# Other durations for TensorE's matmuls in the model that orders a linear-attention layer's instructions

**Profile.** One profiled execution on the slowest core, in us unless ns is written; L12 is line 12 of the kernel. 1 busy time (PEld: TensorE's weight loads), 2 busy tenths in 40 slices (PEclk: granted clock), 3 DMA queues, 4 the chain that ended last, 5 costly groups with the idle time before them and its releaser, 6 DMA issues.

```text
span 1229.6 us, 33733 instructions; the slowest of 8 cores (1224.4 to 1229.6 us)
## 1 busy us (share of the span) xinstructions
PE 914.2 (74%) x13571; PEld 837.8 (68%) x13571; DVE 689.9 (56%) x1514; ACT 493.1 (40%) x991; POOL 160.2 (13%) x139
## 2 busy tenths in 40 slices
PE   1428887877887877778787778878777787877775
PEld 1417776766776767777686677767677776866775
DVE  5225555566555556655555665555566555556653
ACT  2134433444444344443434444343444434344341
POOL 1201110011111001111100111110011111001110
PEclk9758889899988898998989898898989989898996
DMA  9871011010001001100100110000011001001000
GB/s 168 128 117 36 19 37 36 19 36 35 34 22 36 23 32 36 36 25 30 36 24 31 36 36 21 34 36 25 30 35 37 27 28 36 26 29 36 19 13 24
DMA packets 15144, 46.77 MB, mean 38 GB/s; under 512 B 1424, under 2 KB 1424, under 8 KB 14992
## 3 DMA queue, kind: packets, MB, share of 16 engines
q1 hardware_dynamic: 9504, 33.62, 7.6%
q0 software_dynamic: 5488, 11.01, 5.9%
HBM read 38.86 MB, written 16.78 MB: 45 GB/s over the span
## 4 chain that ended last, share of the span: by engine, by line
PE 29%; DVE 29%; issue 22%; ACT 11%; DMA 6%; DVEq 1%; POOL 1%; POOLq 0%; ACTq 0%
PE att L472 7%; PE pjA L472 6%; PE pjB L472 6%; PE pjC L472 6%; DVE junkV L380 4%; DVE x L682 4%; DVE Asb L604 4%; DVE outb L698 3%; DMA wk<-wkT 3%; PE ptr L424 3%; ACT qT L451 2%; DVE ln L417 2%; ACT kev L486 2%; DMA wf<-wfT 2%; ACT YT L670 2%
## 5 line engine op out<-in xcount | busy, mean ns | idle before, releaser
L502 POOL TENSOR_TENSOR rA<-qev,tabS_s 128x512 bf16<-128x512 bf16 x32 | 37.0, 1158 | 883.7 <-ACT qev L486 812.3
L472 PE MATMUL att<-wo,YT 128*128 128x128 bf16 x544 | 98.5, 258 | 7.7 <-ACT YT L670 7.7
L472 PE MATMUL pjC<-wo,YT 128*128 128x128 bf16 x480 | 86.6, 255 | 23.6 <-ACT YT L670 23.6
L472 PE MATMUL pjA<-wo,YT 128*128 128x128 bf16 x544 | 98.1, 257 | 6.6 <-ACT YT L670 6.6
L472 PE MATMUL pjB<-wo,YT 128*128 128x128 bf16 x480 | 86.8, 255 | 5.8 <-ACT YT L670 5.8
L472 PE MATMUL att<-wv,ln1T 128*128 128x128 bf16 x512 | 73.3, 236 | 20.1 <-ACT kev L486 13.1
L472 PE MATMUL pjC<-wv,ln1T 128*128 128x128 bf16 x512 | 70.8, 226 | 18.0 <-ACT kev L486 18.0
L472 PE MATMUL att<-wq,ln1T 128*128 128x128 bf16 x512 | 77.9, 230 | 5.6 <-DMA wq<-wqT 5.6
L472 PE MATMUL pjB<-wf,ln2T 128*128 128x128 bf16 x512 | 77.8, 225 | 0.8 <-ACT ln2T L430 0.8
L472 PE MATMUL pjB<-wv,ln1T 128*128 128x128 bf16 x512 | 66.7, 219 | 15.4 <-ACT kev L486 15.4
L472 PE MATMUL pjA<-wv,ln1T 128*128 128x128 bf16 x512 | 66.6, 221 | 15.2 <-ACT kev L486 15.2
(11 more groups left out here) (152 smaller groups left out, 3016.5 us busy)
## 6 DMA issues: line engine op xcount, KB each, us to landing
xs<-x SPq DMA_DIRECT2D x32, 512.0 KB, 4.0
out<-outb SPq DMA_DIRECT2D x32, 512.0 KB, 2.6
wq<-wqT POOLq DMA_DIRECT2D x1, 2048.0 KB, 21.7
wk<-wkT POOLq DMA_DIRECT2D x1, 2048.0 KB, 33.2
wv<-wvT POOLq DMA_DIRECT2D x1, 2048.0 KB, 46.7
wo<-woT POOLq DMA_DIRECT2D x1, 2048.0 KB, 18.8
wf<-wfT POOLq DMA_DIRECT2D x1, 2048.0 KB, 25.9
tabS_s<-tabS POOLq DMA_DIRECT2D x1, 256.0 KB, 27.6
```

The costliest lines, as they stand in the source:

```text
L472: s.add("tensor", lambda e, o=o, i=i, pj=pj, off=off, lsb=lsb, w_sb=w_sb: e.matmul(pj[:, off:off + 128], lsb[:, i * 128:(i + 1) * 128], w_ ...
L502: s.add("gpsimd", lambda e: e.tensor_tensor(out=rAv, in0=HI, in1=Sb, op=ALU.mult), reads=[src_res, "tabS"], writes=["rA"], tag=f"{tag}_rA")
```

**Starting point.**

| | before |
|---|---|
| time, median of 3 | 1230.82 us (1229.75 to 1231.44) |
| the profiled execution | 1231.35 us, its span 1229.6 us |
| spans of the 8 cores | 1224.4 to 1229.6 us |
| granted TensorE clock, mean of a core | 0.876 to 0.890 |
| TensorE busy (PE) | 914.2 us, 74% |
| TensorE weight load (PEld) | 837.8 us, 68% |
| VectorE busy (DVE) | 689.9 us, 56% |
| ScalarE busy (ACT) | 493.1 us, 40% |
| GpSimd busy (POOL) | 160.2 us, 13% |
| the chain that ended last | PE 29%, DVE 29%, issue 22%, ACT 11%, DMA 6% |

**Reference program.**

```python
def phi(x): return elu(x) + 1.0

def attn(x, Wq, Wk, Wv, Wo):                 # 16 heads of 64
    q, k, v = heads(x @ Wq.T), heads(x @ Wk.T), heads(x @ Wv.T)
    q, k = phi(rope(q)), phi(rope(k))
    def step(carry, qkv):                    # over the 4096 positions
        K_sum, KV = carry
        K_sum = K_sum + k_t
        KV = KV + k_t[..., :, None] * v_t[..., None, :]
        num = einsum('bhd,bhde->bhe', q_t, KV)
        den = maximum(einsum('bhd,bhd->bh', q_t, K_sum), 1e-6)
        return (K_sum, KV), num / den[..., None]
    Y = scan(step, ...)
    return Y @ Wo.T

x = x + attn(layernorm(x), Wq, Wk, Wv, Wo)
x = x + layernorm(x) @ sign(weight).T
```

**Patch.** Three groups of durations in the scheduler's model are changed; all others stay. The 320 matmuls per chunk of the five projections and the 16 of the scores go from 70 to 56 ns, the 16 of the state (`kv`) and the 32 of the output (`Yi`, `Yx`) from 70 to 32 ns. Mask and division get engine and duration as parameters whose values are those of before (VectorE, 700 ns). The rest adds print-outs, parameters with no effect at their values, and three DMA semaphores for ScalarE, which issues no DMA here. The recorded operations, their dependences, their banks and the instructions themselves are the same; what may differ is the order of each engine's instructions, and with it the semaphore waits.

```diff
+MMC = float(os.environ.get("MMC", 56))
+YMC = float(os.environ.get("YMC", 32))
+MASK_ENG = os.environ.get("MASK_ENG", "vector")
+MASK_COST = float(os.environ.get("MASK_COST", 700))
+YDIV_ENG = os.environ.get("YDIV_ENG", "vector")
+YDIV_COST = float(os.environ.get("YDIV_COST", 700))
...
                         start=(i == 0), stop=(i == 7)),
                         reads=[lresA if i < 4 else lresB, wres],
-                        writes=[pjres], tag=f"{tag}_o{o}i{i}")
+                        writes=[pjres], tag=f"{tag}_o{o}i{i}", cost=MMC)
...
-                        reads=[qTh(h), kTh(h)], writes=[abres], tag=f"A{c}_h{h}")
-                s.add("vector", lambda e, g=g, ab=ab: e.tensor_tensor(
+                        reads=[qTh(h), kTh(h)], writes=[abres], tag=f"A{c}_h{h}",
+                        cost=MMC)
+                s.add(MASK_ENG, lambda e, g=g, ab=ab: e.tensor_tensor(
...
-                    reads=[abres, "mask"], writes=[f"A{g}"], tag=f"mask{c}_g{g}")
+                    reads=[abres, "mask"], writes=[f"A{g}"], tag=f"mask{c}_g{g}",
+                    cost=MASK_COST)
...
-                        reads=[kphres, vres], writes=[f"kv{b}"], tag=f"kv{c}_h{h}")
+                        reads=[kphres, vres], writes=[f"kv{b}"], tag=f"kv{c}_h{h}",
+                        cost=YMC)
...
-                        reads=[f"A{h // 4}", vres], writes=[ybres], tag=f"Yi{c}_h{h}")
+                        reads=[f"A{h // 4}", vres], writes=[ybres], tag=f"Yi{c}_h{h}",
+                        cost=YMC)
...
-                        reads=[qTh(h), kvres_r], writes=[ybres], tag=f"Yx{c}_h{h}")
+                        reads=[qTh(h), kvres_r], writes=[ybres], tag=f"Yx{c}_h{h}",
+                        cost=YMC)
...
-                s.add("vector", lambda e, nh=nh, h0=h0, pyv=pyv: e.tensor_tensor(
+                s.add(YDIV_ENG, lambda e, nh=nh, h0=h0, pyv=pyv: e.tensor_tensor(
...
-                    reads=[ybres, f"r16b{p}"], writes=[f"Y{p}"], tag=f"ydiv{c}_p{p}")
+                    reads=[ybres, f"r16b{p}"], writes=[f"Y{p}"], tag=f"ydiv{c}_p{p}",
+                    cost=YDIV_COST)
```

More of the change, by code:

```diff
@@ L38 @@
                 "sync": 1500}
+    INFBUF = tuple(p for p in os.environ.get("SIM_INFBUF", "").split(",") if p)
     def add(self, engine, fn, reads=(), writes=(), dma=False, tag="", cost=None):
@@ L47, in add @@
         for r in writes:
+            if any(r.startswith(p) for p in self.INFBUF):
+                continue
             w = self.lastw.get(r)
@@ L132, in schedule @@
             hist = Counter(); hist_t = Counter()
+            path = []
             while cur is not None:
+                path.append(cur)
                 st = start_t[cur]
@@ L151, in schedule @@
                 print(f"  {k:24s} n={v:5d}  t={hist_t[k]/1000:.1f}us")
+            if os.environ.get('SIM_PATH'):
+                lo, hi = (int(x) for x in os.environ['SIM_PATH'].split(':'))
+                seg = list(reversed(path))[lo:hi]
+                prevt = None
+                for i in seg:
+                    st = done[i] - ops[i]["cost"]
+                    print(f"  path {st/1000:9.2f} {ops[i]['engine'][:3]} "
+                          f"{ops[i]['tag'] or '?'}")
         return order
@@ L304, in build_program @@
         bank_pool = [(att, "att"), (pjA, "pjA"), (pjB, "pjB"), (pjC, "pjC")]
+        for _f in range(int(os.environ.get("SIM_FAKEPOOL", 0))):
+            bank_pool.append((pjC, f"pjF{_f}"))
         bank_ctr = [0]
         def next_bank():
-            b = bank_pool[bank_ctr[0] % 4]
+            b = bank_pool[bank_ctr[0] % len(bank_pool)]
             bank_ctr[0] += 1
@@ L313, in build_program @@
         dsems = {(e, j): ec(nc.semaphore(f"dsem_{e}{j}"))
-                 for e in ("sync", "gpsimd") for j in range(3)}
+                 for e in ("sync", "gpsimd", "scalar") for j in range(3)}
         block = ec(nc.Block())
[L318 to L321, removed]
+        for wsb, wdram, name, weng in ((wq, wq_d, "wq", "gpsimd"),
+                                       (wk, wk_d, "wk", "gpsimd"),
+                                       (wv, wv_d, "wv", "gpsimd"),
+                                       (wo, wo_d, "wo", "gpsimd"),
+                                       (wf, wf_d, "wf", "gpsimd")):
+            s.add(weng,
                   lambda e, a=wsb, b=wdram: e.dma_start(
@@ L759, in emit_engine @@
                     instr.then_inc(sems[name], 1)
-            if name in ("sync", "gpsimd"):
+            if name in ("sync", "gpsimd", "scalar"):
                 nq = sum(1 for op in by_engine[name] if op["dma"])
```

**Effect.** New time over old: 0.9701, so faster.

The changed kernel took 1194.02 us (median) against 1230.92 us for the kernel before: 0.9701 of it, 95% interval 0.9689 to 0.9713, or 36.9 us less. The profiled execution took 1192.69 us, its span is 1190.9 us. All instructions and their numbers are the same; GpSimd's and the DMA queues' streams are too. TensorE, VectorE and ScalarE run in another order.

A forecast was written before the change was run, and what follows sets the result against it. Two stretches in turn bound a chunk: TensorE without a gap, then TensorE waiting on VectorE and ScalarE. An eighth of the q projection's move, 0.45 us x 31 chunks = 14 us, gave 1230.8 - 14 = 1217 us, range 1180 to 1258.

The forecast's parts named there:

- The move that the sum was made of: TensorE, each chunk: q projection (64 x 55 ns = 3.5 us) moves out of TensorE's gapless stretch into its later waits.
- two kinds of stretch: Each chunk: some 10 us of TensorE without a gap, VectorE idle; then TensorE waiting on VectorE and ScalarE chains.
- 3.6 us a chunk: TensorE's waits on the division, second layernorm's small operations and k's evacuation: 50.9 us in 500 us, 14 chunks.
- an eighth: Share expected of the 109 us gain if the q projection moved fully: about 0.45 us a chunk, 14 us in all.
- The reason given for a small gain: q projection needs the layernorm VectorE delivers only shortly before; the model's large VectorE durations stay as they are.
- The way to slower: Eight to sixteen matmuls ahead of the output projection's last; VectorE starts 0.9 us later a chunk: 1259 us; slower 0.34.
- 4.7 + 1.8 us: Less TensorE work a chunk in the model: 336 x 14 ns + 48 x 38 ns = 6.5 us, of about 35 us.

**Why the prediction was right in direction and wrong in size.**

The forecast was 1217 us, 14 us less; the kernel took 1194 us, 37 us less. That everything hung on whether a new order lets waits overlap better was right. The move that the sum was made of did not happen, so the right direction, forecast with a chance of 0.52, was luck as far as that sum goes.

**Main cause.** In each chunk VectorE stood still for 1.1 us ahead of a 0.2 us operation on the layernorm's reciprocal deviation, which ScalarE computes. The new order puts both additions of the FFN residual there, and TensorE's new order finishes the FFN projection in time for them. With these two additions put back behind that operation the changed kernel took 1227.95 us, so 34 of the 37 us are lost again. With the old VectorE order and only this move, beside the new TensorE and ScalarE orders, it took 1192.24 us, the whole gain. It takes both halves: the same move in the kernel before, with TensorE's old order, made it slower (1264.18 us), since the additions then waited 1.7 us a chunk for the projection; and the new TensorE and ScalarE orders with VectorE's old one gave 1228.22 us, 0.35% less than before. TensorE's and ScalarE's orders were exchanged together in all runs, so which of the two the move needs is read from the traces (the projection's last matmuls), not shown by a run.

**The bound.** The prediction saw two kinds of stretch, one of TensorE alone (10 us a chunk) and one in which TensorE waits on VectorE and ScalarE. Right. But it read the second by TensorE's list of waits, and took from it 3.6 us a chunk as what could be had. In that stretch VectorE sets the pace: in one chunk it was busy for 12.6 of the 14.8 us up to the end of `kphi` and for 8.5 of the 10.5 us behind it; the list to read was VectorE's, where one line, 15.5 us in 14 chunks (1.1 a chunk), was the gain. TensorE's list could not tell: in it one wait of 21 us in 500 fell to 3 and another, on VectorE's layernorm, rose from 3 to 21. The operation that ended VectorE's wait, `st_rstd`, even stood in a row that the prediction quoted, as a wait of TensorE.

**The move.** The prediction priced the q projection leaving the first stretch, 3.5 us a chunk at most, and took an eighth, 0.45 us a chunk, with no row behind the eighth. This is the step that failed. The q projection didn't move: it is still mixed with the output projection, in a stretch of 139 matmuls in both traces that went from 10.82 to 10.68 us. What changed was 0.69 us between the end of `kphi` (phi of k) and the last division and 0.40 us ahead of it: 1.2 us a chunk in all, 2.7 times what was priced. The reason given for a small gain was off as well: the layernorm that the q projection needs isn't late. Its last step in a chunk serves the chunk after the next (two buffers), by the recorded dependences; what its transposes stand behind in TensorE's stream is the transposes of the attention's output, in one shared bank. Whether q could be moved was not tried.

**The 0.40 us of the first stretch.** This stretch runs from the first residual to the end of `kphi`. Before, the multiplication `rC` of k ran beside GpSimd's on the same tile:

```profile
612.73 1.36 DVE L506 TENSOR_TENSOR rC<-kev,tabC_s 128x512 bf16<-128x512 bf16 x1
```

```profile
612.66 1.15 POOL L504 TENSOR_TENSOR rB<-kev,tabS_s 128x512 bf16<-128x512 bf16 x1
```

After, ScalarE evacuates the first half of k ahead of its two small operations, GpSimd starts sooner, and the layernorm's last step meets it instead:

```profile
631.86 1.35 DVE L441 TENSOR_SCALAR ln<-x,st_rstd,st_nmr 128x1024 bf16<-128x1024 f32 x1
...
633.13 0.41 DVE L530 TENSOR_TENSOR rC<-kev,tabC_s 128x512 bf16<-128x512 bf16 x1
```

```profile
631.51 1.15 POOL L528 TENSOR_TENSOR rB<-kev,tabS_s 128x512 bf16<-128x512 bf16 x1
```

`rC` fell from a median of 1.36 to 0.41 us, `ln<-x` rose from 0.81 to 1.35: 0.95 won, 0.54 lost, 0.41 net. This comes with TensorE's and ScalarE's new orders: in the run that kept VectorE's old order beside them `rC` took 0.41 us too. There the stretch won 0.35 us and the one of TensorE alone lost 0.28, so the time hardly moved: 1228.22 us. The Trainium skill, "SBUF — State Buffer", section "Who interferes with whom", says that VectorE with two SBUF inputs and GpSimd's reads lock each other out for whole instructions, and that the one that comes second waits; the rows of `rC`, which has two SBUF inputs, agree with it: begun 0.07 us behind a GpSimd instruction of 1.15 us, it took 0.95 us longer. So does the other order: before, GpSimd's `rA` began 0.39 us behind `ln<-x` and took 1.43 us instead of 1.16. But `ln<-x` reads one large tile and not two, which that sentence doesn't cover; that it took 0.54 us longer beside GpSimd is what the rows show.

**The way to slower.** The prediction feared that a model with a faster TensorE would delay the output projection where the clock is low. Its price, 1259 us, lay 1 us outside its own range. The granted clock did fall, from 0.884 to 0.831 on the core whose rows are shown, yet the kernel got faster: it fell between the end of `kphi` and the last division (0.90 to 0.71), where TensorE is not what the time waits for, and stayed at 0.77 in the stretch of TensorE alone, where it is.

**The part of the change that did it.** The 56 ns for the wide matmuls; with the narrow ones left at 70 ns the kernel took 1197.58 us, a ratio of 0.9725 (0.9684 to 0.9766) that can't be told from that of the whole change. The narrow ones alone were not run. Recomputed with the kernel's own `schedule()`, 70 and 32 ns leave VectorE's small operation ahead of both additions, as before. The prediction had summed both, 4.7 + 1.8 us, and not parted them.

**What to carry to other kernels.**

When a change alters the order alone, list the waits of the engine that has no slack in each stretch, and ask for each wait which ready work could stand ahead of it; here one 0.2 us operation put ahead of 1.4 us of other work cost 34 of 1231 us. A move on one engine pays only with the producer's order to match: the same two additions moved forward gained 3% with the new orders of TensorE and ScalarE and lost 2.7% with the old ones. The distances between starts that the trace shows (55 to 56 ns) are the durations to try in a scheduler's model, since they decide which of two projections is finished first; that nearer to the trace means faster isn't shown, as 56 ns is the one value that was run beside 70.

**What the runs showed of the hardware.**

With TensorE's order held, a longer wait of VectorE cost twice here. In three pairs that differ in VectorE's order alone, the stretch of TensorE alone also grew, with 139 matmuls in it each time: 10.68 us at a granted clock of 0.77 to 11.08 at 0.74, with the additions put back; 10.82 at 0.77 to 11.23 at 0.73, with only the additions moved in the kernel before; and to 11.3 at 0.73 with the whole new VectorE order on the old others (mean of 13 chunks ahead of 712 us, see below). It is no rule across TensorE's orders: the kernel before has the wait of 1.1 us and the changed one hasn't, and that stretch is at 0.77 in both. Why the clock differs was not tried. In the first 4 us of that stretch matmuls of the changed kernel start 107 ns apart (a granted clock of 0.50, the lower of the two levels):

```profile
652.05 0.31 PE L496 MATMUL pjC<-wo,YT 128*128 128x128 bf16 x1
652.15 0.31 PE L496 MATMUL att<-wo,YT 128*128 128x128 bf16 x1
652.26 0.31 PE L496 MATMUL pjC<-wo,YT 128*128 128x128 bf16 x1
```

The Trainium skill, "TensorE: Matmul & The Clock Gate", section "Wait — 56ns, not 53.3ns?", gives 106.7 and 55.6 ns between starts for 128 columns; the trace agrees with both, at 107 and 55 to 56.

In the run with VectorE's new order on the old others the granted clock had a third level, 0.81, from 712 us on on the profiled core (on four others from about 100 us on), and there matmuls start 66 ns apart:

```profile
718.08 0.24 PE L541 MATMUL pjA<-wk,ln1T 128*128 128x128 bf16 x1
718.14 0.24 PE L541 MATMUL pjB<-wk,ln1T 128*128 128x128 bf16 x1
718.20 0.24 PE L541 MATMUL pjA<-wk,ln1T 128*128 128x128 bf16 x1
```
